# Running sums from two-part exponentials, and an earlier copy of the turned probabilities, in stage one of a decoder layer

**Profiler page.** How to read it: one execution, slowest core, us unless ns; L and a number is a source line. 1 busy time by engine, 2 the same in 40 slices (tenths; PEclk the granted TensorE clock), 3 DMA queues, 4 the chain that set the end, 5 groups by cost and what they waited for, 6 DMA issues and landing times. The chain is left out here.

```text
span 398.2 us, 7004 instructions; the slowest of 8 cores (395.2 to 398.2 us)
## 1 busy us (share of the span) xinstructions
PE 371.2 (93%) x2626; PEld 344.3 (86%) x2626; DVE 271.8 (68%) x608; ACT 250.4 (63%) x453; POOL 226.9 (57%) x215
## 2 busy tenths in 40 slices
PE   7989999997978898799999999999999999988793
PEld 7888998986978797699999999999999999977673
DVE  3649759697577899459569569569579566553654
ACT  4655553735128557678778778788978988575132
POOL 2758586495314757396586586586586556633030
PEclk9999999999899999899999999999999999999999
DMA  7952737210004005007007007000420310010000
GB/s 209 250 178 88 233 107 185 81 54 0 2 15 162 1 12 200 2 0 265 1 2 265 0 2 263 3 29 26 183 72 13 132 53 4 0 53 2 0 2 13
DMA packets 7808, 31.47 MB, mean 79 GB/s; under 512 B 2144, under 2 KB 2400, under 8 KB 5600
## 3 DMA queue, kind: packets, MB, share of 16 engines
q1 hardware_dynamic: 7776, 31.04, 23.5%
HBM read 30.90 MB, written 0.13 MB: 78 GB/s over the span
## 5 line engine op out<-in xcount | busy, mean ns | idle before, releaser
L139 PE MATMUL b_slot<-wb_hi,ctx_features_hi 128*128 128x256 f32 (+1 forms) x208 | 62.1, 299 | 1.5 <-PEq L162 1.0
L140 PE MATMUL b_slot<-wb_lo,ctx_features_hi 128*128 128x256 f32 (+1 forms) x208 | 58.6, 282 | 0.0
L141 PE MATMUL b_slot<-wb_hi,ctx_features_lo 128*128 128x256 f32 (+1 forms) x208 | 58.2, 280 | 0.0
L1639 PE MATMUL b_slot<-pT,vx 128*128 128x256 f32 (+1 forms) x208 | 51.4, 387 | 2.9 <-ACT rsum_rows L1160 2.5
L775 POOL TENSOR_TENSOR wb_lo<-wb_raw,wb_hi 128x512 fp32r<-128x512 f32 (+1 forms) x16 | 38.5, 2408 | 18.9 <-DVE q_lo L1320 7.6
L1639 PEld LDWEIGHTS b_slot<-pT,vx 128*128 128x128 f32 (+1 forms) x208 | 38.7, 193 | 7.6 <-ACT pT L1132 2.8
L1332 DVE TENSOR_REDUCE mxp<-b_slot 128x1 f32<-128x800 f32 (+1 forms) x32 | 30.9, 986 | 15.0 <-PE b_slot L141 14.9
L139 PEld LDWEIGHTS b_slot<-wb_hi,ctx_features_hi 128*128 128x128 f32 (+1 forms) x208 | 38.3, 184 | 2.5 <-issue 1.7
L1117 ACT ACTIVATE probs_cross<-b_slot,mxx 128x800 f32<-128x800 f32 (+1 forms) x32 | 29.5, 926 | 16.3 <-DVE mxx L1336 15.8
L140 PEld LDWEIGHTS b_slot<-wb_lo,ctx_features_hi 128*128 128x128 f32 (+1 forms) x208 | 38.3, 184 | 0.7
L141 PEld LDWEIGHTS b_slot<-wb_hi,ctx_features_lo 128*128 128x128 f32 (+1 forms) x208 | 38.5, 185 | 0.0
(11 more groups left out here) (331 smaller groups left out, 1141.1 us busy)
## 6 DMA issues: line engine op xcount, KB each, us to landing
wb_raw<-dram_w_group SPq DMA_DIRECT2D x8, 1024.0 KB, 9.2
wp_raw<-dram_w_proj SPq DMA_DIRECT2D x8, 512.0 KB, 3.9
vg_raw<-dram_abc_vg SPq DMA_DIRECT2D x3, 1024.0 KB, 7.8
sqk_raw<-dram_abc_sqk SPq DMA_DIRECT2D x3, 768.0 KB, 5.7
wo_raw<-dram_abc_wo SPq DMA_DIRECT2D x4, 512.0 KB, 4.3
ff_raw<-dram_w_gate SPq DMA_DIRECT2D x2, 1024.0 KB, 6.8
ff_raw<-dram_w_up SPq DMA_DIRECT2D x2, 1024.0 KB, 7.7
ff_raw<-dram_w_down SPq DMA_DIRECT2D x2, 1024.0 KB, 7.0
```

The costliest lines, as they stand in the source:

```text
L139: pe.matmul(out, lh, rh, start=first, stop=False, **kw)
L140: pe.matmul(out, lh, rl, start=False, stop=False, **kw)
L141: return pe.matmul(out, ll, rh, start=False, stop=last, **kw)
L1639: last = pe.matmul(at("OX", g)[:, 0, 0:2 * P], vx[g % 2][0:r, t], pT[m % 2][0:r, i], start=t == 0, stop=t == CT - 1)
```

**Old kernel.**

| | us |
|---|---|
| time, median of 3 runs (lowest to highest) | 401.21 (400.93 to 401.35) |
| the profiled execution's own time | 400.21 |
| its span on the slowest core | 398.2 (all cores 395.2 to 398.2) |
| TensorE matmuls, busy | 371.2 (93%) |
| VectorE, ScalarE, GpSimd, busy | 271.8 (68%), 250.4 (63%), 226.9 (57%) |
| wait of TensorE in step 0 before A2 | 1.27 |
| a ScalarE copy or exponential of 128x512 | 0.58 to 0.64 |
| the product of pv and rZ on GpSimd, 128x512 | 1.29 |
| granted TensorE clock, mean of a core | 0.989 to 0.999 |

**Reference program.**

```python
def _chunk_abc(q, k, v, s):
    scale = q.shape[-1] ** (-0.5)
    z = jax.lax.cumlogsumexp(s, axis=2)
    g = jnp.exp(jnp.concatenate([z[:, :, :1], z[:, :, :-1]], axis=2) - z)
    p = jnp.exp(s - z)
    ...
    def step_k(hk, x):
        q_t, k_t, p_t, g_t = x
        hk = hk * g_t[:, :, None, :] + k_t[..., None] * p_t[:, :, None, :]
        return (hk, jnp.einsum('bhk,bhkm->bhm', q_t, hk))
    _, okT = jax.lax.scan(step_k, hk0, (qT, kT, pT, gT))
    pvT = jax.nn.softmax(okT, axis=-1)
    ...
    def step_v(hv, x):
        pv_t, v_t, p_t, g_t = x
        hv = hv * g_t[..., None] + p_t[..., None] * v_t[:, :, None, :]
        return (hv, jnp.einsum('bhm,bhmv->bhv', pv_t, hv))
    _, ovT = jax.lax.scan(step_v, hv0, (pvT, vT, pT, gT))
    return jnp.moveaxis(ovT, 0, 2)
...
s = jnp.clip(to_heads(hidden_states @ Ws, M), CLAMP_MIN, CLAMP_MAX)
o = jnp.transpose(_chunk_abc(q, k, v, s), (0, 2, 1, 3))
g = (hidden_states @ Wg).reshape(b, t, H, DV)
o = o * jax.lax.rsqrt(jnp.mean(jnp.square(o), axis=-1, keepdims=True) + EPS) * g_norm_weight
o = o * (g * jax.nn.sigmoid(g))
return o.reshape(b, t, VALUE_DIM) @ Wo
```

**Modification.** E_parts are two fp32r tensors in the room of the first part of the weights w_sqk, which are not read between the projections of a step and the next split. In steps 1 to 3 ScalarE writes the high part of E there, GpSimd the low part, and the running sums are six fp32r products of these with an fp32r copy of the causal mask, where they were three fp32 products of E. Step 0 keeps the old form. ScalarE copies RT ahead of the high part of E and of the next queries and keys, where it came behind the latter. RT takes the room of ok. In the feed-forward stage four semaphores become one, with the same waits.

```diff
+        E_parts = [z[:, 0] for z in w_sqk]
+        causal_r = sb("causal_r", [P, 2 * P], F32R)
+        ok, pv, R = (sb(n, [P, TT, NP, P]) for n in ("ok", "pv", "R"))
+        RT = ok
...
             pool.tensor_copy(const["ident16"][:], ident[:])
+            pool.tensor_copy(causal_r[:], causal[:, 0:2 * P])
...
+            def exponentials_low(i):
+                pool.wait_ge(s["e_high"], i)
+                pool.tensor_tensor(E_parts[1], E[:], E_parts[0].bitcast(F32), ALU.subtract).then_inc(s["e_low"], 1)
...
                 if i + 1 < STEPS:
+                    exponentials_low(i + 1)
                     split_vg(i + 1)
                     split_wo(i)
...
                 if i + 1 < STEPS:
                     exponentials(i + 1)
-                    queries_keys(i + 1)
                 sl.wait_full(act, "RT", i)
                 sl.release(act.activation(flat(RT), at("RT", i)[:, 0, :], ACT.Copy), "RT", i)
                 if i + 1 == STEPS:
                     break
+                act.wait_ge(s["e_ready"], i + 2)
+                act.activation(E_parts[0], E[:], ACT.Copy).then_inc(s["e_high"], 1)
+                queries_keys(i + 1)
                 high_vg(i + 1)
                 high_wo(i)
...
                 z, tri, ones = at("Z", i)[:, 0, :].rearrange("p (t n) -> p t n", t=TT), causal[:, 0:P], causal[:, P:2 * P]
+                if i:
+                    pe.wait_ge(s["e_low"], i)
+                    for n, z0 in enumerate(E_parts):
+                        pe.matmul(z[:, 0], causal_r[:, 0:P], z0[:, :, 0, :], start=n == 0, stop=n == 1)
+                    for n, z0 in enumerate(E_parts):
+                        pe.matmul(z[:, 1], causal_r[:, P:], z0[:, :, 0, :], start=n == 0, stop=False)
+                        m = pe.matmul(z[:, 1], causal_r[:, 0:P], z0[:, :, 1, :], start=False, stop=n == 1)
+                    sl.filled(m, "Z", i)
+                    return
                 pe.matmul(z[:, 0], tri, E[:, :, 0, :], start=True, stop=True)
                 pe.matmul(z[:, 1], ones, E[:, :, 0, :], start=True, stop=False)
```

**Predicted.** TensorE's work bounds stage one except step three's wait for R. Savings of 2.0 us and about 0.4, less about 0.7, leave some 1.1 us lead by step two, lost in that wait: 401.0 us, range 399.6 to 402.3.

**Effect.** The kernel now needs 0.57% more time.

The changed kernel took 403.21 us (median of five runs) against 401.06 us for the kernel before, a ratio of 1.0057 with a 95% interval of 1.0033 to 1.0081. One of the five took 444.55 us, with the cores of one die at a lower clock; the ratio leaves it out, and the median of the other four is 403.10 us. The change makes the kernel slower, by 2.0 to 2.2 us in these runs. Measured once more beside other runs of the kernel before, it took 402.72 against 401.26 us, ratio 1.0034 (1.0012 to 1.0057), so 1.5 to 2.2 us is the size to explain.

What follows compares the result with a forecast made beforehand.

Steps and rivals of the forecast that it cites:

- What the products save: Running sums on TensorE: six products take 0.72 us instead of 1.40, 0.68 us less in each of three steps, 2.0 in all.
- The earlier copy of the turned probabilities: Step nought: TensorE waits 1.27 us until these are copied; copying them first brings that forward by about 0.4 us.
- TensorE is 1.1 us ahead by step two: Stage one: after the savings and about 0.7 us taken back in step nought, TensorE leads by some 1.1 us.
- the later split of the values' weights: Step nought: high parts of the next values' weights start about 1.0 us later relative to TensorE, taking back about 0.7 us.
- the chain of step three stays where it was: Weight splits, last fetch, gates, then R: begins 1.1 us ahead, loses 1.0 us on ScalarE; TensorE just waits longer.
- 1.0 us of lateness: ScalarE: one more copy of about 0.5 us and a wait for turned probabilities cost the step-three chain 1.0 us.
- The rival that I named: Step three: wait of 1.91 us grows to 3 to 4, clock stays low longer, 402.3 us; all slower outcomes 0.23.

**Why the prediction was wrong.**

The changed kernel was forecast at 401.0 us, no different from before, and took 403.21 us (402.72 when measured again, 1.5 us over the kernel before beside it).

**The main cause.** The change delays the chain on which step three hangs, so TensorE waits longer for the probabilities, and the clock stays low for longer behind that wait. The chain, in step two, is: ScalarE hands over the values' weights, GpSimd splits them and then the output weights, only then is the last output weight block fetched, ScalarE waits for it, and gates, softmax and R stand behind it. In both traced executions of the changed kernel the turn of R came 7.75 us after ScalarE began to copy that block, on all sixteen cores; in the kernel before on four of eight, while on the other four something else ended last and the wait was at its shortest, 1.47 us. With that block taken out of the chain, by copying and splitting it after R, the kernel took 399.93 us with the change and 399.86 us without: the penalty is gone as far as the times show, with up to a microsecond hidden in their scatter at most. And the kernel before with nothing but 1.0 us of idle work on ScalarE in step three took 402.74 us, the changed kernel beside it 402.72.

**What the products save: right.** 0.68 us a step was forecast for the running sums as six fp32r products; they take 0.78 us instead of 1.40, 0.62 less. The earlier copy of the turned probabilities brings the next products of step nought forward by 0.54 us (the gap from turn to product is 1.33 us instead of 1.87, on every core within 0.01), where 0.4 was forecast.

**That TensorE is 1.1 us ahead by step two: wrong, and the step that failed.** It was not ahead at all: 47.84 us from step nought to step two, 47.82 before. I had counted one price, 0.7 us for the later split of the values' weights. The rows show others. How far TensorE of the changed kernel is ahead, on core four of both, both counted from the turn of R of step nought:

| place | us ahead |
|---|---|
| step nought: product with the turned probabilities | 0.54 |
| running sums, start (TensorE waited for the low part of E) | 0.00 |
| running sums, end | 0.61 |
| values and gates, start | 0.49 |
| first product with the masked scores of step one | 0.00 |
| turn of R, step one | -0.09 |
| first product of the outputs, step one | -0.53 |
| running sums, end | 0.08 |
| turn of R, step two | 0.03 |

The wait for the low part of E takes all that the earlier copy had given. For the later split of the values' weights I had counted 0.7 us; up to the start of the values and gates 0.12 us goes, and TensorE does not wait for their low part by these rows. The next 0.49 us goes because GpSimd's split of the output weights starts 9.1 us after the turn of R instead of 8.15 and meets VectorE's scaling of 8 columns, which then takes up to 1.45 us instead of 0.17; the masks behind it come late, and TensorE waits for them. The 0.44 us in step one goes in the same way: beside GpSimd's next split a subtraction of VectorE takes 1.77 us instead of 1.17, and the low part of the turned outputs comes late. With the two parts written by VectorE, and ScalarE and GpSimd as before, step nought to step two took 47.00 us. With the parts on ScalarE and GpSimd but the turned probabilities copied in their old place it took 47.16. So the gain of the sums is real, and it was chiefly the new order that ate it, by making two engines late that looked idle.

**That the chain of step three stays where it was: wrong in consequence.** I set 1.0 us of lateness against a lead of 1.1 us. The 1.0 us came as forecast: the last split of output weights before the fetch ends 11.5 us after the turn of R in step two, 10.5 before. The stretch from that turn to the next took 22.80 us, and 23.18 in the repeat, instead of 22.13. A lead of 1.1 us would have covered that, but there was none, so the whole chain came late.

**What the wait costs: named, but taken for unlikely.** The rival that I named was this wait growing to 3 to 4 us and the clock staying low, 402.3 us; all the ways to a slower kernel together had a chance of 0.23. The wait was 1.47 to 1.96 us on the cores of the kernel before and is 2.25 to 3.01 us now (2.17 to 3.18 in the repeat), less than the rival had it, and that was enough. From the turn of R to stage two a core took about 15.65, 16.8 or 18.0 us; of the kernel before four cores took the first and four the second, of the changed kernel two the first, three the second and three the last. Around that stretch the granted clock was at half for 0, 3.4 or 6.8 us, in this order: 1.7 us of a core's time in the mean before, 3.8 us in either execution of the changed kernel. The mean rose by 0.69 us, by 0.77 in the repeat. The kernel's time is that of its slowest core, and the slowest of the profiled execution, with 401.3 us, was one of these three.

**How much is which.** In the repeat: 0.02 us from the steps up to two, 1.05 us in step three, 0.77 us behind it in the mean of the cores, 1.8 us in all, against 1.5 us by the medians of the times, which go by the slowest core and not by the mean. The kernel with the idle copy shows the same gap: 0.99 and 1.04 us in the trace, 1.5 us in the time. In the first profiled execution step nought also came 0.96 us late, a part of the first weights being copied 0.8 us later; with the new tensor, the copy and the placement alone the kernel took 400.45 us against 400.46, and in the repeat the start was as in all other kernels, so I count that as chance. Whether it had a part in the first comparison's 2.0 to 2.2 us can't be told, since its other runs have no trace.

**Order or parts.** Both halves of the change are slow alone: the copy of the turned probabilities moved ahead, with the old sums, gives a ratio of 1.0036, the sums in parts with the old order 1.0034, and the whole change 1.0034 to 1.0057. They don't add up. That both act through one wait would explain it and fits the rows, where the last split before the fetch ends 10.96 us (order) and 11.25 us (parts) after the turn of R in step two instead of 10.52, but no run tests it by itself. Written by VectorE the parts cost nothing that can be measured (1.0013, interval from 0.9999), but gain nothing either: TensorE comes 0.8 us earlier to step two and is 0.64 us ahead at the turn of R in step three, and 0.45 us of that goes in the stretch behind, where the clock was at half for 3.0 us in the mean instead of 1.7.

**What to carry to other kernels.**

Before a saving on the busiest engine is added up over the steps, find the next place at which that engine waits and follow what it waits for back through the other engines; a saving ahead of that place is worth only what the other chain moves too, and if the longer wait lets the clock fall it is worth less than nothing. When a copy is added or an order changed on an engine with idle time, look up what its queue hands on and to whom: here 1.0 us on ScalarE moved GpSimd's splits, and with them a fetch and a VectorE instruction. The repair that worked was at the wait, not at the change, and it gained 1.4 us without the change too (399.86 against 401.26 us): work that nobody needs yet, and that waits for a transfer, does not belong ahead of the gates.

**What the runs showed of the hardware.**

A VectorE instruction on 8 columns grew from 0.17 us to 0.84 and 1.45 us when it met a GpSimd instruction, and ended within 0.05 us of that instruction's end in both cases. The subtraction that centres 512 columns took 0.69 us alone and, beside GpSimd's split of 1536 columns in step one, 1.17 us in the kernel before and 1.77 in the changed one, where the split ran on for longer beside it. Masks whose input comes from PSUM took 0.89 to 0.96 us each in all four steps of the kernel before, beside a split or not.

The clock's price comes in steps. In all ten traced executions the stretch from the turn of R in step three to stage two took about 15.65, 16.8 or 18.0 us on a core (within 0.25) and hardly anything between, and the granted clock, read in windows of 1 us from 5 us ahead of that turn, was at 0.50 for none of the time, for 3.4 us or for 6.8 us, in this order, on all 80 cores. The long one came on 3 of 8 cores in the changed kernel, 2 in its repeat, 4 with the idle copy, 4 with the parts in the old order, 1 with the new order alone, 1 with the parts on VectorE, and none in the kernel before; every core that had it had waited 2.17 us or more for R, while the longest wait in the kernel before was 1.96. But one core that waited 1.47 us had 16.7 and another with the same wait 15.66, so the wait alone does not settle which step a core takes. The Trainium skill, page "TensorE: Matmul & The Clock Gate", section "What's actually happening", says that the clock gate which follows TensorE's activity has two settings, half and full rate. The windows agree, with 0.50 inside a low stretch and 1.00 outside, and values between only where a window holds both.
